# Fourth layer of a graph network: edge projections laid down first, the gather adds the source rows onto them

## The diff under test

The fourth layer gets a function of its own, `sum_messages`; `sum_by_target` keeps the second layer alone, with the same instructions as before. In the new function TensorE projects a group four groups ahead; ScalarE copies the projection from PSUM into the row tile, of which there are now eight instead of four; the indirect DMA carries `compute_op=ALU.add`, so that it adds the source rows to what is in the tile; ScalarE rectifies the row tile in place, and TensorE multiplies from it. The message tile and VectorE's addition are gone. The one-hot matrices of a group are made by one VectorE instruction instead of eight. A gather waits for its group's projection to be copied.

```diff
-            def messages(g, q, fetches):
-
-                dve.wait_ge(fetched[q], fetches * 16 * G + prior[q])
-                dve.sem_inc(tick, 1)
-                for c in range(2):
-                    dve.wait_ge(m_ready, 2 * g + c + 1)
-                    nc.vector.tensor_tensor(out=msg[:, q % 2, 4 * c:4 * c + 4, :], in0=p_msg[:, c], in1=rows[:, q, 4 * c:4 * c + 4, :], op=ALU.add).then_inc(pre_ready, 1)
...
+    L, LK = 4, 8
+    idx = s.sb("idx", [P, L, G], I32)
+    rows = s.sb("rows", [P, LK, G, D])
...
+            def fetch(g, k):
+
+                q = k % L
+                pool.wait_ge(idx_ready, g + 1)
+                pool.sem_inc(tick, 1)
+                pool.wait_ge(pre_ready, 2 * g + 4)
+                pool.sem_inc(tick, 1)
+                for j in range(G):
+                    nc.gpsimd.indirect_dma_start(rows[:, k, j, :], None, Dr.table, bass.IndirectOffsetOnAxis(idx[:, q, j:j + 1], 0),
+                                                 compute_op=ALU.add).then_inc(fetched[q], 16)
...
+            def projected(g, k):
+
+                for c in range(2):
+                    act.wait_ge(m_ready, 2 * g + c + 1)
+                    act.wait_ge(summed, 2 * g + c + 1)
+                    act.sem_inc(tick, 1)
+                    nc.scalar.copy(rows[:, k, 4 * c:4 * c + 4, :], p_msg[:, c]).then_inc(pre_ready, 1)
+
+            def positive(g, k, fetches):
+
+                act.wait_ge(fetched[k % L], fetches * 16 * G + prior[k % L])
+                act.sem_inc(tick, 1)
+                for c in range(2):
+                    part = rows[:, k, 4 * c:4 * c + 4, :]
+                    nc.scalar.activation(part, part, ACT.Relu).then_inc(msg_ready, 1)
+
+            def group(g, k, fetches, ahead):
+
+                positive(g, k, fetches)
+                if ahead:
+                    numbers(g + L, k % L)
+                    projected(g + L, (k + L) % LK)
...
+            def one_hots(g, h):
+
+                nc.vector.tensor_tensor(out=hot[:, h], in0=K.lane[:].unsqueeze(1).broadcast_to([P, G, P]),
+                                        in1=K.dst_f[:, bass.ds(g * G, G)].unsqueeze(2).broadcast_to([P, G, P]), op=ALU.is_equal).then_inc(hot_ready, 1)
...
+            for q in range(L):
+                projections(q, q, 1)
+            with nc.tensor.Fori(0, NG // LK - 1) as i:
+                for k in range(LK):
+                    projections(i * LK + k + L, k % L, 2 * i + k // L + 2)
+                    sums(i * LK + k, k)
```

More of the change, by code:

```diff
@@ L1177, in _, with sum_by_target @@
             sp.wait_ge(stored, 16 * NI + 16)
-def sum_by_target(nc, K, Dr, A, s, gine):
+def sum_by_target(nc, K, Dr, s):
     L = 4
@@ L1187, in sum_by_target @@
     p_sum = s.ps("p_sum", [D, 2, 4, P])
[L1188 to L1192, removed]
     fetched = K.soft
@@ L1195, in sum_by_target @@
     K.soft_count = [n + NG // L * G * 16 for n in prior]
-    hot_ready, summed, added, tick, m_ready, pre_ready, msg_ready, idx_ready = (
-        s.sem(n) for n in ("hot", "summed", "added", "tick", "m", "pre", "msg", "idx"))
-    used = pre_ready if gine else summed
+    hot_ready, summed, added, tick, idx_ready = (s.sem(n) for n in ("hot", "summed", "added", "tick", "idx"))
     with nc.Block() as block:
[L1200 to L1212, removed]
         @block.gpsimd
@@ L1220, in fetch @@
                 if again:
-                    pool.wait_ge(used, 2 * (g - L) + 6)
+                    pool.wait_ge(summed, 2 * (g - L) + 6)
                     pool.sem_inc(tick, 1)
@@ L1239, in numbers @@
                 nc.scalar.copy(idx[:, q, :], K.src_i[:, bass.ds(g * G, G)]).then_inc(idx_ready, 1)
-            def positive(g, h):
-                for c in range(2):
-                    act.wait_ge(pre_ready, 2 * g + c + 5)
-                    part = msg[:, h, 4 * c:4 * c + 4, :]
-                    nc.scalar.activation(part, part, ACT.Relu).then_inc(msg_ready, 1)
             def group(g, q, again, ahead):
@@ L1251, in group @@
                     numbers(g + 3, (q + 3) % L, again)
-                if gine:
-                    positive(g, q % 2)
             for q in range(3):
@@ L1271, in one_hot, with group @@
                 to, weight = K.dst_f[:, bass.ds(g * G + j, 1)], K.ew[:, bass.ds(g * G + j, 1)]
[L1272 to L1275, removed]
+                ins = nc.vector.tensor_scalar(hot[:, h, j, :], K.lane[:, 0:P], to, weight, ALU.is_equal, ALU.mult)
                 if j % 4 == 3:
                     ins.then_inc(hot_ready, 1)
-            def messages(g, q, fetches):
-                dve.wait_ge(fetched[q], fetches * 16 * G + prior[q])
-                dve.sem_inc(tick, 1)
-                for c in range(2):
-                    dve.wait_ge(m_ready, 2 * g + c + 1)
-                    nc.vector.tensor_tensor(out=msg[:, q % 2, 4 * c:4 * c + 4, :], in0=p_msg[:, c], in1=rows[:, q, 4 * c:4 * c + 4, :], op=ALU.add).then_inc(pre_ready, 1)
-            def group(g, q, last, fetches):
+            def group(g, q, last):
                 at = load_values(nc, DVE, K.dst_i[0:1, bass.ds(g * G, G)], N)
@@ L1300, in group @@
                     nc.vector.tensor_tensor(out=window, in0=window, in1=p_sum[:, j // 4, j % 4, :], op=ALU.add).then_inc(added, 1)
-                if gine and not last:
-                    messages(g + 1, (q + 1) % L, fetches)
             for j in range(G):
                 one_hot(0, 0, j)
-            if gine:
-                dve.sem_inc(pre_ready, 4)
-                messages(0, 0, 1)
             with nc.vector.Fori(0, NG // L - 1) as i:
                 for q in range(L):
-                    group(i * L + q, q, False, i + 1 + (q + 1) // L)
+                    group(i * L + q, q, False)
             for q in range(L):
-                group(NG - L + q, q, q == L - 1, NG // L)
+                group(NG - L + q, q, q == L - 1)
         @block.tensor
@@ L1320, in _ @@
                     g, h = i * L + q, q % 2
[L1321 to L1329, removed]
+                    pe.wait_ge(fetched[q], (i + 1) * 16 * G + prior[q])
                     for c in range(2):
@@ L1332, in _ @@
                         pe.wait_ge(added, g * G + 4 * c + 4)
-                        if gine:
-                            pe.wait_ge(msg_ready, 2 * g + c + 1)
                         for j in range(4 * c, 4 * c + 4):
-                            mm = nc.tensor.matmul(p_sum[:, c, j % 4, :], msg[:, h, j, :] if gine else rows[:, q, j, :], hot[:, h, j, :], start=True, stop=True)
+                            mm = nc.tensor.matmul(p_sum[:, c, j % 4, :], rows[:, q, j, :], hot[:, h, j, :], start=True, stop=True)
                         mm.then_inc(summed, 1)
@@ L2025, in _, with sum_messages, load, numbers @@
             sp.wait_ge(stored, 16 * NI + 16)
+def sum_messages(nc, K, Dr, A, s):
+    L, LK = 4, 8
+    idx = s.sb("idx", [P, L, G], I32)
+    rows = s.sb("rows", [P, LK, G, D])
+    hot = s.sb("hot", [P, 2, G, P])
+    aT = s.sb("attrT", [16, L, GE])
+    p_sum = s.ps("p_sum", [D, 2, 4, P])
+    p_msg = s.ps("p_msg", [P, 2, 4, D])
+    landed = [s.sem(f"landed{q}") for q in range(L)]
+    fetched = K.soft
+    prior = [K.soft_count[q] for q in range(L)]
+    K.soft_count = [n + NG // L * G * 16 for n in prior]
+    hot_ready, summed, added, tick, m_ready, pre_ready, msg_ready, idx_ready = (
+        s.sem(n) for n in ("hot", "summed", "added", "tick", "m", "pre", "msg", "idx"))
+    with nc.Block() as block:
+        @block.sync
+        def _(sp):
+            def load(g, q):
+                nc.sync.dma_start(aT[:, q, :], A["attr16T"][:, bass.ds(g * GE, GE)]).then_inc(landed[q], 16)
+            for q in range(L):
+                load(q, q)
+            with nc.sync.Fori(1, NG // L) as i:
+                for q in range(L):
+                    sp.wait_ge(m_ready, 2 * (i * L + q - L) + 2)
+                    sp.sem_inc(tick, 1)
+                    load(i * L + q, q)
+        @block.gpsimd
+        def _(pool):
+            def fetch(g, k):
[7 more added lines that the diff above has]
+                                                 compute_op=ALU.add).then_inc(fetched[q], 16)
+            with nc.gpsimd.Fori(0, NG // LK) as i:
+                for k in range(LK):
+                    fetch(i * LK + k, k)
+        @block.scalar
+        def _(act):
+            act.sem_inc(summed, 2 * LK)
+            act.sem_inc(pre_ready, 2)
+            def numbers(g, q):
+                nc.scalar.copy(idx[:, q, :], K.src_i[:, bass.ds(g * G, G)]).then_inc(idx_ready, 1)
+            def projected(g, k):
[15 more added lines that the diff above has]
+                    projected(g + L, (k + L) % LK)
+            for q in range(L):
+                numbers(q, q)
+                projected(q, q)
+            with nc.scalar.Fori(0, NG // LK - 1) as i:
+                for k in range(LK):
+                    group(i * LK + k, k, 2 * i + k // L + 1, True)
+            for k in range(LK):
```

(58 more changed lines are left out.)

## The program it belongs to

```python
# fourth layer, per edge and per node (h is the normalized, rectified node table)
e = (edge_feat @ We1 + be1) @ We2 + be2             # 16 features of an edge to 128
msg = jax.nn.relu(e + node_feat[src])               # source row added, rectified
pooled = jax.ops.segment_sum(msg, dst, num_segments=node_feat.shape[0])
h = (1.0 + eps) * node_feat + pooled
h = jax.nn.relu(_bn(h @ Wm1 + bm1, g1, b1, m1, v1)) @ Wm2 + bm2
return _bn(h, g2, b2, m2, v2)
```

## The kernel as it stood

| what | value |
|---|---|
| median time | 6758.84 us |
| profiled execution, its own time | 6752.12 us |
| profiled execution, span | 6750.9 us |
| PE busy in the span | 3912.3 us (58%) |
| DVE busy in the span | 3776.0 us (56%) |
| POOL busy in the span | 3673.8 us (54%) |
| ACT busy in the span | 1427.5 us (21%) |
| fourth layer's sum, first gather to last accumulator add | 5616.64 to 6665.58 us |

### Its profile

The page is one execution under the profiler, slowest core; times in us unless marked ns, Lnnn a source line. Parts: engine busy times, 40 slices in busy tenths (PEclk is TensorE's granted clock), DMA queues, the critical chain, the costliest instruction groups (busy, mean ns, idle before and its releaser), DMA issues. The chain is left out here.

```text
span 6750.9 us, 105522 instructions
## 1 busy us (share of the span) xinstructions
PE 3912.3 (58%) x23087; PEld 3150.4 (47%) x23088; DVE 3776.0 (56%) x9252; ACT 1427.5 (21%) x3668; POOL 3673.8 (54%) x3791
## 2 busy tenths in 40 slices
PE   5756777777779843333344444444317765666666
PEld 4645555655556533333333222222216654665566
DVE  7836666767669333333444444444467774444443
ACT  5714444444420110000002000000003322111111
POOL 0016666666631027777761777777604435777773
PEclk9958888888889655555656555555558875566657
DMA  3028777777744112121213888888944432222221
GB/s 98 4 72 243 235 228 228 231 232 233 233 119 103 35 37 53 52 52 52 52 44 106 272 275 276 274 267 273 220 94 131 132 98 62 59 59 59 59 59 44
DMA packets 906170, 920.65 MB, mean 136 GB/s; under 512 B 329848, under 2 KB 744650, under 8 KB 905994
## 3 DMA queue, kind: packets, MB, share of 16 engines
q1 hardware_dynamic: 754906, 542.66, 29.1%
q0 software_dynamic: 138544, 371.96, 17.4%
q10 hardware_dynamic: 12672, 5.51, 0.4%
HBM read 678.28 MB, written 241.47 MB: 136 GB/s over the span
## 5 line engine op out<-in xcount | busy, mean ns | idle before, releaser
L1224 POOL DMA_INDIRECT sum_rows<-table,sum_idx x1664 | 1574.5, 946 | 832.1 <-issue 505.5
L1503 POOL DMA_INDIRECT edges_kv<-kv,edges_idx x896 | 921.0, 1028 | 462.4 <-issue 272.7
L933 POOL DMA_INDIRECT by_src<-edges_rows,edges_pos x832 | 865.5, 1040 | 539.8 <-issue 323.5
L1300 DVE TENSOR_TENSOR a_acc<-a_acc,sum_p_sum 128x128 f32 x1664 | 476.0, 286 | 767.8 <-PE sum_p_sum L1336 763.1
L1336 PE MATMUL sum_p_sum<-sum_hot,sum_rows 128*128 128x128 f32 x1664 | 388.7, 427 | 662.7 <-DMA sum_rows<-table,sum_idx 662.7
L706 PE MATMUL edges_p_attr<-k_wekv,edges_attr 128*128 128x256 f32 x1664 | 569.4, 502 | 269.5 <-ACT edges_rows L781 269.4
L1336 PEld LDWEIGHTS sum_p_sum<-sum_hot,sum_rows 128*128 128x128 f32 x1664 | 360.5, 329 | 690.9 <-issue 690.9
L1582 DVE TENSOR_TENSOR edges_kv<-edges_kv,edges_ekv 128x1024 f32<-128x1024 f32 x224 | 264.9, 1224 | 610.8 <-DMA edges_kv<-kv,edges_idx 610.8
L1336 PE MATMUL sum_p_sum<-sum_hot,sum_msg 128*128 128x128 f32 x1664 | 384.3, 424 | 378.2 <-ACT sum_msg L1246 378.2
L706 PEld LDWEIGHTS edges_p_attr<-k_wekv,edges_attr 128*128 128x128 f32 x1664 | 400.8, 253 | 345.2 <-ACT edges_rows L781 276.0
L1336 PEld LDWEIGHTS sum_p_sum<-sum_hot,sum_msg 128*128 128x128 f32 x1664 | 359.4, 328 | 399.2 <-issue 399.2
(11 more groups left out here) (368 smaller groups left out, 7950.9 us busy)
## 6 DMA issues: line engine op xcount, KB each, us to landing
edges_ekv<-by_src SPq DMA_DIRECT2D x112, 1024.0 KB
v<-edges_kv SPq DMA_DIRECT2D x112, 512.0 KB, 4.0
sum_vv<-v SPq DMA_DIRECT2D x112, 512.0 KB, 3.9
edges_attr<-in_attr128T SPq DMA_DIRECT2D x104, 512.0 KB
edges_near<-h_in SPq DMA_DIRECT2D x832, 48.0 KB
sum_rows<-by_src SPq DMA_DIRECT2D x112, 264.0 KB, 3.0
edges_src_b<-rel SPq DMA_DIRECT2D x112, 256.0 KB
edges_dst_b<-dst SPq DMA_DIRECT2D x104, 256.0 KB
```

The costliest lines, as they stand in the source:

```text
L933: nc.gpsimd.indirect_dma_start(Dr.by_src0, bass.IndirectOffsetOnAxis(pos[:, q, j:j + 1], 0), rows[:, q % 2, j, :], None).then_inc(scattere ...
L1224: nc.gpsimd.indirect_dma_start(rows[:, q, j, :], None, Dr.table, bass.IndirectOffsetOnAxis(idx[:, q, j:j + 1], 0)).then_inc(fetched[q], 16)
L1300: nc.vector.tensor_tensor(out=window, in0=window, in1=p_sum[:, j // 4, j % 4, :], op=ALU.add).then_inc(added, 1)
L1503: nc.gpsimd.indirect_dma_start(kv[:, q, j, :], None, Dr.kv, bass.IndirectOffsetOnAxis(idx[:, q, j:j + 1], 0)).then_inc(fetched[q], 16)
```

## Measured

Run time went up by 8.3%.

The changed kernel took 7322.5 us (median of 8 runs, 7313.64 to 7326.25) against 6758.94 us: a ratio of 1.0831, with a 95% interval of 1.0819 to 1.0842. It is 564 us slower. The profiled execution had a span of 7321.2 us against 6750.9 us, 570.3 us more; the one before ran 6.8 us under its own median (6752.12 against 6758.94 us), the one after at its median.

A forecast was written before the change was run, and what follows sets the result against it. The prediction took GpSimd's issuing of gathers to bound the fourth layer. A start some 4.5 us later, less one 686 ns addition at the end, summed to +4 us and 6763 us, range 6754 to 6930 us.

The forecast's parts named there:

- GpSimd's issuing of gathers sets the layer's time: Fourth layer: 832 gathers at 1.249 us each take 1039 us, nearly the whole stage; GpSimd waits for no other engine.
- The number of gathers stays, so their time stays: Fourth layer's gathers: their number is unchanged, and the addition inside them, which no row prices, adds nothing to the sum.
- sum of +4 us: Whole kernel: first gather some 4.5 us later, one 686 ns addition saved at the end; +4 us, 0.06%.
- the strongest way to be slower: Fourth layer's gathers: adding costs GpSimd more to describe, 1028 against 944 ns, 70 us, 6833 us; chance of slower 0.46.
- The two source reads: Adding gathers: a skill text says a reduce primitive needs two read descriptors per chunk; no run showed it, no size given.
- ScalarE has room, and four groups ahead is enough: Fourth layer's groups: ScalarE gains about 2.6 us in a period of 10 us; no gather should wait for projections.
- The start and the end of the layer: Fourth layer's borders: first gather waits for a projection, some 4.5 us later; last group saves one 686 ns addition.
- half of the 3.77 us of matmuls: Fourth layer's start: the first gather waits for the load, this part of TensorE's projections and one more copy, until about 5621 us.

## Afterwards

### Why the prediction was wrong

**The cause.** The kernel became slower by 564 us because a gather that adds keeps GpSimd busy for 1549 ns where a plain one takes 944 ns, and GpSimd issues the 832 gathers of this layer back to back: 832 x 605 ns = 503 us. Put alone into the old order, the addition made the kernel 512 us slower; taken alone out of the new order, it gave 495 of the 564 us back. Another 48 us come from the one-hots: with eight small instructions instead of one large one, and all else as changed, the kernel took 7274.5 instead of 7322.5 us. The start of the layer costs 7 us. By the trace these are 503, 51 and 7 us, 561 of the 564.

**GpSimd's issuing of gathers sets the layer's time: right.** It did before (0.94 us and 0.30 us of "issue" for each gather, nothing else) and does after. It is also why the gain was nothing: VectorE's addition and its eight one-hots were taken from an engine that already waited for rows. And it is why the loss came through in full: nothing stood between a longer gather and the layer's end.

**The number of gathers stays, so their time stays: this step failed.** The prediction's sum of +4 us, to 6763 us, put the addition inside the gather at nothing, since no row had a price for it. That an adding gather might cost GpSimd more was named as the strongest way to be slower, which was the right mechanism, but it was sized by the nearest row there was, a plain gather of 1 KB rows: 84 ns, 70 us, 6833 us. The measured price was 605 ns, seven times that, and the range ended at 6930 us, where it came to 7322.5 us. A row of a plain gather with more bytes was no bound for an operation of another kind: with each row of the adding gather cut to half its length its time did not move at all (1549 ns), and with 64 rows instead of 128 it fell only to 1422 ns, while a plain gather fell from 944 to 901. So the addition costs 605 ns at 128 rows and 521 at 64: halving the bytes of each row left all of its price, halving the rows most of it. What GpSimd does in that time stays open.

**The two source reads.** The prediction cited the Trainium skill (Collectives: The Full Stack, The bandwidth ceiling), by which a reduce primitive needs two source reads, and drew no term from it. The trace does not settle whether an adding gather does: the bytes counted stayed at 65 KB for each gather, while the DMA engines' time for one rose from 4.0 to 8.7 engine-us, for which its smaller packets (144 instead of 32) may be the reason as well. Either way this was not what cost the time: with rows of half the length the engines' time for a gather fell to 6.1 engine-us, and each gather still held GpSimd for 1549 ns.

**ScalarE has room, and four groups ahead is enough: right.** The prediction had ScalarE's two added copies fit into a group's period, and the projections four groups ahead keep every gather from waiting. No gather waited for a projection after the first, and with the addition alone taken out of the new order the idle time ahead of a gather was the same 0.30 us.

**The larger one-hot was not in the sum.** It takes 1.23 us on VectorE, less than the eight it replaces took together (8 x 0.31 us), and VectorE is idle most of the time (busy for 46 of 200 us after the change); the prediction did not mention it. It lengthened 97 of the 832 gathers, and the mean of all by 61 ns: 51 us by the trace, 48 us by the run with small one-hots. Off the critical path is not the same as without effect on the engine that is on it.

**The start and the end of the layer.** The prediction let the first gather start 4.5 us later, since it now waits for a projection; it was 7.1 us. The step that was off is "half of the 3.77 us of matmuls": by the code the 16 records of that row were the eight projections of one group, two records to each, so all 3.8 us had to pass, and 0.8 us lay between the last copy and the first gather. At the end the last group was to save 0.7 us, one addition; from the start of the last gather to the last addition it took 10.77 us before and 10.74 us after, with a gather that is 0.6 us longer in it, so that was about right and is too small to matter.

### What to carry to other kernels

Before work is folded into an instruction, ask which engine issues it: here the addition went from an idle VectorE (686 ns twice in a group) to GpSimd, which bounded the layer, at 605 ns for each of eight gathers. An operation in a mode that no row prices needs a measurement of that mode, or a range that admits not knowing. And look at what shares something with the bounding engine: a VectorE instruction that saves its own time can lengthen the gather that starts beside it.

### What was not expected of the hardware

A gather that starts while VectorE runs the large one-hot (128x1024, two inputs in SBUF, the on-chip buffer, 1.23 us) finishes a fixed time after that instruction has ended. In the changed kernel the one-hot ended at 6209.29 us and the gather of 6208.75 at 6210.71: 1.42 us later, 0.13 us less than an undisturbed 1.55 us. With the addition taken out of the gather the one-hot ended at 6011.94 us and the gather of 6011.01 at 6012.76: 0.82 us later, 0.13 us less than 0.945 us. All 97 lengthened gathers of the first kernel ended 1.41 to 1.43 us behind the one-hot, and 98 of the second 0.80 to 0.83 us behind it. This reads as if a gather does some 0.13 us of its work and is then held until VectorE is done. The longest one, 2.60 us, fits: it started 0.05 us into a one-hot, and 1.23 - 0.05 + 1.42 us is 2.60. A gather that had started 1.16 us ahead of the one-hot was not lengthened (1.55 us at 6206.90 us).

Not every VectorE instruction does this. The small one-hots, with one source tile, left no gather longer than 1.65 us. With an adding gather in the old order, 102 gathers started during VectorE's own addition of rows and projections, which has two inputs as well, but one of them in PSUM (two instructions of 0.69 us); none of these took longer than 1.57 us. The Trainium skill (SBUF — State Buffer, SBUF: two separate sides) says that VectorE with two SBUF inputs and a GpSimd instruction that reads SBUF exclude each other on a shared pair of ports, and the one that starts second is held for the whole instruction. The lengths of the gathers agree with that. Those of the one-hots do not show its other side: where a one-hot started while a gather was under way, in 81 of the 104 groups, it took 1.22 to 1.23 us all the same. That it is this pair of ports was not measured.

An adding gather also goes out in other packets: 144 for 128 rows and 79 for 64 (8880 packets over 112 gathers), against 32 for a plain one of either size; at 128 rows both kinds carry 65 KB. That is close to one packet for each row and 16 more. The DMA engines' time for each gather doubles, from 4.0 to 8.7 engine-us. That would matter in a stage where they, and not GpSimd, set the pace.
